# Later weight checks, a ring of running sums, an earlier bias add and single output tiles in a decoder layer

### What is the reference?

```python
def attn(x, Wq, Wk, Wv, Wo):                # 64 channels
    Q = elu(x @ Wq.T) + 1.0
    Kf = elu(x @ Wk.T) + 1.0
    V = x @ Wv.T
    KV_sum = jnp.cumsum(Kf[..., :, None] * V[..., None, :], axis=1)
    K_sum = jnp.cumsum(Kf, axis=1)
    num = jnp.einsum('bsk,bskm->bsm', Q, KV_sum)
    den = jnp.einsum('bsk,bsk->bs', Q, K_sum)[..., None]
    return num / (den + 1e-06) @ Wo.T

def xattn(x, context, Wq, Wkv, Wout, bout): # 16 heads of 64, 1601 context rows
    k, v = jnp.split(context @ Wkv, 2, axis=-1)
    # query row i (of n_q = 2048) may look only at context row j with j % n_q == i;
    # the 447 query rows without such a row get the mean of v
    ...
    return out @ Wout + bout

def ffn(x, w1_w, w1_s, w2_w, w2_s, h1_w, h1_s, h2_w, h2_s, w3_w, w3_s):  # hidden size 1024
    h = silu((x @ w1_w.T) * w1_s) * ((x @ w2_w.T) * w2_s)
    h = gelu((h @ h1_w.T) * h1_s)
    h = gelu((h @ h2_w.T) * h2_s)
    return (h @ w3_w.T) * w3_s

x = _layernorm(x + attn(x, ...))
x = _layernorm(x + xattn(x, ctx, ...))
x = _layernorm(x + ffn(x, ...))
```

### What was edited?

The first look moves from step 2 to step 3 of the first layer pass, and step 4 takes two. `state` becomes a ring of five entries: an index replaces the copy from the last entry to the first. At the end of the attention stage VectorE's `cross_biased(2)` goes ahead of `second_moments(1)`, ScalarE's `split_x_hi(0)` ahead of the copy of `numT`, and `first_residual(3, 1)` moves from behind gate 0 to the end of `last_chunk`. `first_moments(2)` moves from `last_chunk` to behind gate 1, `split_x_lo(1)` from gate 3 to 4, `first_moments(3)` from gate 1 to 6. The first half of the last output chunk is taken as two single tiles.

```diff
-LOOKS_IN_STEP = [[0, 0, 1, 1, 1, 1, 1], [2, 1, 1, 2, 1, 1, 2], [2, 1, 1, 2, 1, 1, 1], [2, 1, 1, 2, 1, 1, 0]]
+LOOKS_IN_STEP = [[0, 0, 0, 1, 2, 1, 1], [2, 1, 1, 2, 1, 1, 2], [2, 1, 1, 2, 1, 1, 1], [2, 1, 1, 2, 1, 1, 0]]
...
-PARTS = [(1, 0, 4), (0, 0, 4), (3, 0, 2), (3, 2, 4), (2, 0, 2), (2, 2, 3), (2, 3, 4)]
-ACT_PARTS = (2, 3, 4)
+PARTS = [(1, 0, 4), (0, 0, 4), (3, 0, 2), (3, 2, 4), (2, 0, 1), (2, 1, 2), (2, 2, 3), (2, 3, 4)]
+ACT_PARTS = (2, 3, 4, 5)
...
+        def state_of(n, t):
+            return (TT * n + t) % (TT + 1)
...
                 if last:
                     keep_x2T(n - 3)
+                    split_x_hi(0)
                 act.wait_ge(num_done, n + 1)
                 nc.scalar.copy(numT[0:KH + 1, :], numT_ps).then_inc(num_copied, 1)
-                if last:
-                    split_x_hi(0)
...
             def states(n, first=False):
 
-                if not first:
-                    dve.wait_ge(state_step, (TT + 1) * n)
-                    nc.vector.tensor_copy(state[0:KH, 0, :], state[0:KH, TT, :]).then_inc(state_step, 1)
-                else:
+                if first:
                     nc.vector.memset(state[:, :, :], 0.0).then_inc(state_step, 1)
                 for t in range(TT):
-                    dve.wait_ge(state_step, (TT + 1) * n + t + 1)
-                    nc.vector.tensor_tensor(state[0:KH, t + 1, :], delta_ps[:, t, :], state[0:KH, t, :],
+                    dve.wait_ge(state_step, TT * n + t + 1)
+                    nc.vector.tensor_tensor(state[0:KH, state_of(n, t + 1), :], delta_ps[:, t, :], state[0:KH, state_of(n, t), :],
                                             ALU.add).then_inc(state_step, 1)
...
                 if n + 1 == CHUNKS - 1:
                     fill_mean()
-                if n:
+                    cross_biased(n)
                     second_moments(n - 1)
-                cross_biased(n)
-                if n + 1 < CHUNKS - 1:
+                else:
+                    if n:
+                        second_moments(n - 1)
+                    cross_biased(n)
                     first_moments(n)
...
                 first_residual(n, 0)
                 cross_biased(n)
-                first_moments(n - 1)
+                first_residual(n, 1)
...
-                    if s == 0 and i == 0:
-                        first_residual(CHUNKS - 1, 1)
...
                     if s == 0:
                         if i == 1:
+                            first_moments(CHUNKS - 2)
+                        if i == 4:
+                            split_x_lo(1)
+                        if i == 6:
                             first_moments(CHUNKS - 1)
-                        if i == 3:
-                            split_x_lo(1)
...
-                pe.wait_ge(state_step, (TT + 1) * (n + 1))
+                pe.wait_ge(state_step, TT * (n + 1) + 1)
...
-                    if n == 2 and t == 2:
+                    if n == 2 and t % 2 == 0:
                         mm.then_inc(tile_done, 1)
```

More of the change, by code:

```diff
@@ L1157, in take_output @@
                 else:
-                    dve.wait_ge(tile_done, 1)
+                    dve.wait_ge(tile_done, t0 // 2 + 1)
                 b = banks[t0]
@@ L1181, in _ @@
             hidden(3)
-            pairs = itertools.count(5)
+            pairs, tiles = itertools.count(5), itertools.count(1)
             for j in range(2, STORES):
@@ L1188, in _ @@
                 else:
-                    dve.wait_ge(tile_read, 1)
+                    dve.wait_ge(tile_read, next(tiles))
                 third_moments(j)
@@ L1299, in numerators @@
                     nc.tensor.matmul(numT_ps[:, cols], kv1[n % 2][:, t, KH:2 * KH + 1], sT[:, t, :], start=True, stop=False)
-                    mm = nc.tensor.matmul(numT_ps[:, cols], state[:, t, :], qT[n % 2][:, cols], start=False, stop=True)
+                    mm = nc.tensor.matmul(numT_ps[:, cols], state[:, state_of(n, t), :], qT[n % 2][:, cols], start=False, stop=True)
                 mm.then_inc(num_done, 1)
```

### What does the profiler show before the change?

How to read it: one execution, slowest core, us unless ns; L and a number is a source line. 1 busy time by engine, 2 the same in 40 slices (tenths; PEclk the granted TensorE clock), 3 DMA queues, 4 the chain that set the end, 5 groups by cost and what they waited for, 6 DMA issues and landing times.

```text
span 374.7 us, 5044 instructions
## 1 busy us (share of the span) xinstructions
PE 359.7 (96%) x1772; PEld 299.6 (80%) x1772; DVE 279.1 (74%) x562; ACT 234.3 (63%) x417; POOL 68.7 (18%) x105
## 2 busy tenths in 40 slices
PE   8999997999996999999999999999999999999993
PEld 4888796778785788888888997778888888888892
DVE  3358877789997389776677649977949968666775
ACT  2044465686566596867859327548778677785821
POOL 1302462355042010011001021000011001000023
PEclk9999999999999799999999999999999999999998
DMA  7996881549587648757964412304674965870002
GB/s 237 331 255 244 299 323 62 146 134 172 167 322 216 178 114 266 195 181 225 267 174 132 156 66 76 113 3 132 203 229 137 276 194 154 261 229 2 0 30 90
DMA packets 27903, 65.47 MB, mean 175 GB/s; under 512 B 2209, under 2 KB 2914, under 8 KB 27490
## 3 DMA queue, kind: packets, MB, share of 16 engines
q0 software_dynamic: 17632, 36.70, 36.5%
q1 hardware_dynamic: 9170, 26.81, 20.5%
q10 hardware_dynamic: 1072, 1.59, 1.2%
HBM read 52.51 MB, written 8.39 MB: 163 GB/s over the span
## 4 chain that ended last, share of the span: by engine, by line
PE 85%; DVE 7%; ACT 3%; DMA 2%; issue 2%; SPq 0%; POOLq 0%; POOL 0%; DVEq 0%; ACTq 0%
PE ps L1408 55%; PE ps L1368 11%; PE ps L1429 7%; PE ps L1277 3%; DMA wout<-in_wout 2%; PE ps L1335 2%; PE ps L1290 2%; DVE stats L855 2%; PE ps L1240 1%; PE ps L1236 1%; PE ps L1260 1%; DVE R L1035 1%; ACT R L668 1%; DVE RT L996 1%; PE ps L1299 1%
## 5 line engine op out<-in xcount | busy, mean ns | idle before, releaser
L1408 PE MATMUL ps<-Z_hi,a_blk 128*128 128x512 f32 x448 | 176.3, 394 | 3.3 <-issue 3.3
L1408 PE MATMUL ps<-Z_lo,a_blk 128*128 128x512 f32 x448 | 175.8, 392 | 0.0
L988 DVE TENSOR_TENSOR Z_lo<-R,Z_hi 128x512 fp32r<-128x512 f32 x128 | 81.6, 693 | 49.8 <-ACT Z_hi L646 49.8
L1408 PEld LDWEIGHTS ps<-Z_hi,a_blk 128*128 128x128 f32 x448 | 85.1, 190 | 22.2 <-issue 4.4
L1408 PEld LDWEIGHTS ps<-Z_lo,a_blk 128*128 128x128 f32 x448 | 85.1, 190 | 17.8
L646 ACT CAST Z_hi<-R 128x512 fp32r<-128x512 f32 x128 | 70.3, 620 | 4.7 <-DVE R L1035 4.6
L699 ACT ACTIVATE R<-ps,scales 128x512 f32<-128x512 f32 x48 | 31.1, 686 | 16.6 <-PE ps L1408 16.6
L509 POOL DMA_DIRECT2D a_blk<-weight_sums x16 | 14.1, 881 | 114.5 <-PE ps L1408 114.0
L1035 DVE SCALAR_TENSOR_TENSOR R<-ps,scales,R 128x512 f32<-128x512 f32 x32 | 23.7, 745 | 10.6 <-ACT R L668 10.6
L668 ACT ACTIVATE R<-ps,scales 128x512 f32<-128x512 f32 x32 | 21.9, 688 | 15.0 <-PE ps L1368 14.9
L1429 PE MATMUL ps<-W_out,Z_hi 128*128 128x256 f32 x128 | 30.9, 283 | 0.0
(11 more groups left out here) (116 smaller groups left out, 478.2 us busy)
## 6 DMA issues: line engine op xcount, KB each, us to landing
a_blk<-weight_sums POOLq DMA_DIRECT2D x16, 1024.0 KB, 5.6
a_blk<-in_ffn_w POOLq DMA_DIRECT2D x12, 1024.0 KB, 6.1
w_orig<-in_ffn_w SPq DMA_DIRECT2D x32, 352.0 KB, 3.3
prep<-in_ffn_w POOLq DMA_DIRECT2D x8, 512.0 KB, 8.4
weight_sums<-prep SPq DMA_DIRECT2D x2, 2048.0 KB, 8.7
W<-in_ffn_w POOLq DMA_DIRECT2D x1, 2048.0 KB, 9.0
x2T_kept_rows<-x2T_all SPq DMA_DIRECT2D x4, 512.0 KB, 3.8
xT<-in_x_feat SPq DMA_DIRECT2D x3, 512.0 KB, 10.3
```

The costliest lines, as they stand in the source:

```text
L988: nc.vector.tensor_tensor(Z[z][1][:, k, :], raw[:, k, :], Z[z][0][:, k, :].bitcast(F32), ALU.subtract).then_inc(z_ready[z], 1)
L1408: mm = nc.tensor.matmul(ps[:, banks[m], :], a[:, k, m * P:(m + 1) * P], z[part][:, k, :], start=(FRESH[p] and k == 0 and part == 0), stop= ...
```

### How fast was the old version?

| | |
|---|---|
| median of 3 runs | 373.4 us |
| the profiled execution | 376.4 us, span 374.7 us, mean granted clock 0.988 |
| TensorE matmul busy | 359.7 us, 96% |
| VectorE, ScalarE, GpSimd busy | 279.1, 234.3, 68.7 us |
| chain that ended last | TensorE 85%, VectorE 7%, ScalarE 3%, DMA 2% |
| TensorE waits, longest first | 3.3 us ahead of L1408, 1.5 us on `sT` at L1327, 1.5 us on `ub` L900 at L1277, 0.8 us on `state` L877 at L1299, 0.5 us on `res` L923 and 0.5 us on `R` L1035 at L1368 |
| last matmul, end of the span | about 368.1 us, 374.7 us |

### What was expected?

The prediction took TensorE, busy 96% of the span, to bound the kernel. Gains of 6.0 us in the layer passes, 1.6 us net at the attention's end and 0.3 us at the end made 7.9 us: 365.6 us, range 364.3 to 368.3.

### What happened to the run time?

The kernel now needs 1.4% less time.

The kernel after takes 369.55 us (median of 4 runs, 369.43 to 370.26). Beside runs of the kernel before on the same chip it is faster: ratio 0.986, 95% interval 0.9821 to 0.9899. The predicted 365.6 us was 4 us too low against 369.55 us, which lies above the range of 364.3 to 368.3 us. By the ratio, applied to the 373.4 us, the time is 368.2 us, just inside the range. The forecast gain was 7.9 us; measured it is 3.9 us against the 373.4 us, 5.2 us by the ratio, and 6.0 us when both kernels were run again on one chip.

A forecast was written before the change was run, and what follows sets the result against it.

The forecast's parts named there:

- ahead of step 3: First layer pass: TensorE's 3.27 us wait stems from ScalarE idling 2.96 us on weights before the gelus; it goes.
- The rival: First layer pass: the weight block under full DMA load held the step; gap and low clock stay; slower given 0.02.
- The clock: After the idle time in the first layer pass: granted clock 0.63 slows 13 matmuls; some 2.7 us come back.
- Two checks in step 4: First layer pass: they delay VectorE's fourth sum by about 1 us, which its 2 us in hand should cover.
- The attention's end: Waits on running sum, bias add and residual go, some time is given back later; net 1.6 us gained.
- gate 2: Gates after attention: waits of 0.85, 1.50 and 0.5 us go, 0.3 us returns; 2.5 to 2.9 us gained.
- the split features: Gates after attention: their second half now stands behind the moments, so a wait of 0.3 us comes back.
- gate 10: Later gates: last chunk's moments stand where VectorE has no idle time; TensorE should wait about 1.2 us.
- The end: Last output tile: single tiles spread VectorE's work so it is there in time; 0.3 us gained.
- the passes: First layer pass: 3.27 us of idle time and some 2.7 us of low clock go; 6.0 us gained.

### Why was the prediction right in kind and too large?

The main cause, stated outright: the change gains mostly because the first weight check no longer stands ahead of the gelus on ScalarE. With that move alone the kernel took 370.96 us against 374.97 us before on the same chip, 4.0 us less; with it alone undone the changed kernel took 373.27 us instead of 369.55 us, 3.7 us more. Everything else in the change is worth 1.4 to 1.7 us. (The numbers with 369.55 us compare two sessions; the changed kernel's medians in two sessions differ by 0.3 us.)

**What held TensorE ahead of step 3.** The prediction took the 3.27 us of idle time that the profile puts down to nothing ("issue") for a wait on ScalarE, which itself waited 2.96 us for a load. Right: with the check a step later the idle time was gone, and with it put back it returned (2.90 us), each time behind cast, table load and first gelu. The rival, that a late weight block held the step, falls: the blocks are the same and the idle time went with the check alone.

**The clock: the term that was mis-sized.** The prediction gave it 2.7 us, 13 matmuls at half speed, read from one trace. That trace was of an execution of 376.4 us. A second profile of the same kernel, of 374.84 us, shows about 8 such matmuls, 1.6 us, and so does one with only the check put back into the changed kernel. Over 36 executions the kernel before took 373.3 to 377.6 us, 5 of them at a mean granted clock of 0.995 to 0.996 and 373.3 to 373.5 us, 26 at 0.990 to 0.993 and about 375 us, 5 at 0.987 to 0.988 and 376 us or more. So the idle time costs about 3 us always (3.27, 3.05 and, with the check put back, 2.90 us) and the half clock behind it from next to nothing to 2.7 us, 1.6 us as a rule. That the quickest executions had hardly any of it is inferred from their mean clock and time; no trace shows one. The prediction also subtracted the long clock loss from 373.4 us, the time of executions that had hardly any: it read the loss from one execution and the base from others, though the profiled one stood 3 us above the median. This step failed, and it made about 2.7 of the 4 us between 365.6 and 369.55 us. That the time reckoned by the ratio, 368.2 us, falls inside the range is luck: it rests on slower executions of the kernel before than the 373.4 us from which the forecast subtracted.

The Trainium skill, TensorE: Matmul & The Clock Gate, "What's actually happening", says that the number of slow matmuls is "run-variable" and gives 6, 11 or 14 for one kernel; it speaks of the start of a kernel. The two traces agree with that for idle time in the middle of one, with 8 and 13. Once the idle time was gone, four executions of a kernel lay within 0.4 to 1.0 us of each other, in five groups of four.

**Two checks in step 4.** The prediction counted only 1 us of VectorE, with 2 us in hand. It missed the buffers. There are two for the weights under check, so the load of a piece waits for the check two pieces before it: with two checks in step 4, the load for step 5 waits until the first of them is through. It left at 132.2 us, beside a 1 MB weight block, and landed in 5.6 us, so ScalarE stood 3.43 us ahead of the gelus of step 5 and passed its lateness on to the second pass, where TensorE was idle for 0.64 us. With one check moved from step 4 to a later pass the kernel took 368.54 us beside 369.24 us, and the first two passes 101.68 us instead of 102.65. That is the same kind of wait that the change was to remove, turned up again one step later with more slack before it.

**The attention's end.** The forecast was 2.5 to 2.9 us gained at gate 2 (the third of the 16 gate products) and 1.2 us given back at gate 10. Measured in the traces, gate 2 starts 3.7 us earlier (69.44 to 65.71 us): no wait for the split features came, and each removed wait was worth 0.2 to 0.4 us more than the idle time shown for it. At gate 10 TensorE did wait (0.93 us idle, 1.1 us by the start times), since the moments sit where VectorE has no idle time. Not foreseen was gate 14: a VectorE subtraction takes 3.35 us, where its like takes 0.69, while GpSimd adds the cross attention's residual, and costs TensorE another 1.1 us. In the kernel before the same pair met as well, but the subtraction took 1.75 us and TensorE did not wait. With the moments moved to gate 2, where VectorE has idle time, the kernel took 367.65 us instead of 369.55; the wait at gate 14 had gone, that at gate 10 had shrunk to 0.30 us, and the gates took 32.5 us instead of 34.3. So the late moments cost 1.9 us, more than the 1.2 us expected; the net gain by the start of the hidden layers was 1.0 to 1.2 us, forecast 1.6.

The Trainium skill, SBUF — State Buffer, "Who interferes with whom", says that a VectorE instruction with two SBUF inputs contends with a GpSimd instruction that reads SBUF. The trace agrees: 3.35 us for the subtraction beside GpSimd's addition of 2.43 us, 0.68 us for the next one without it. The weight loads that GpSimd issues just ahead were not tried apart, but the traces speak for the addition: the subtraction before, at 85.01 us, ran wholly while GpSimd was issuing such loads (83.34 to 86.26 us) and took 0.69 us. The slow one ends 0.55 us after the end of the addition, in the kernel before (1.75 us long), in the changed one (3.35 us) and with the moments moved (1.75 us) alike, so its length is set by how long before that end it starts.

**The end.** Forecast 0.3 us, measured 0.4 us from the last matmul to the end of the span (6.5 to 6.1 us): VectorE now waits for the last tile instead of coming late to it.

**The sum**, from the second trace of the kernel before (span 373.1 us) to that of the kernel after (367.7 us): 2.7 us earlier at the first gate, 1.7 us longer gates, 4.0 us shorter first two passes, 0.4 us at the end: 5.4 us. The forecast of 7.9 us had the passes at 6.0 us, 2.0 us too much, and the attention's end at 1.6 us instead of 1.0 us. The rest of the 4 us, 1.5 us, is the base: this trace is of an execution of 374.84 us, and the forecast started from 373.4.

### What carries over to other kernels?

A wait that a profile puts down to nothing is found by looking which engine fed the stalled step and what that engine itself waited for; a low-priority load at the head of its list stalls everything behind it. When such work is moved a step later, count the buffers: if a step then takes as many pieces as there are buffers, the load for the next step can leave only within it. That does no harm where there is slack: later passes of the kernel before have such steps, and TensorE waits behind none of them. Before a loss is read from a trace, compare the profiled execution's time with the median: where they differ by more than the term at stake, the term has to be read from a second profile. Extra work for an engine goes where the trace shows it idle, not merely later.

### What was not expected of the hardware?

- After about 3 us of idle time TensorE ran at the lower of its clock levels (spacing 0.427 us instead of 0.227) for about 8 matmuls of 128x512 in one trace and 13 in another of the same kernel; in a third trace, of the changed kernel with the check put back, the slow ones began only after three of the usual spacing. Idle times of 0.85 and 1.50 us in the traces of the kernel before were followed by a granted clock of 1.00.
- A 352 KB load that shared the DMA engines with a 1 MB block landed in 5.6 us where the median of all 32 is 3.3 us.
- An f32 subtraction of two 128x512 tiles on VectorE took 3.35 us beside a GpSimd addition of 2.43 us, and 0.68 us without it; beside GpSimd's issuing of loads alone it took 0.69 us.
